# A selective-scan and mixture-of-experts layer: sigmoid from Tanh, shared slots on ScalarE and GpSimd, low part of x on GpSimd

**Profiler page.** How to read it: one execution, slowest core, us unless ns; L and a number is a source line. 1 busy time by engine, 2 the same in 40 slices (tenths; PEclk the granted TensorE clock), 3 DMA queues, 4 the chain that set the end, 5 groups by cost and what they waited for, 6 DMA issues and landing times.

```text
span 548.3 us, 7923 instructions
## 1 busy us (share of the span) xinstructions
PE 490.6 (89%) x1668; PEld 275.3 (50%) x1668; DVE 483.6 (88%) x1150; ACT 467.7 (85%) x922; POOL 472.2 (86%) x439
## 2 busy tenths in 40 slices
PE   2149699999899989999899989999899998999996
PEld 1025355564455544555455644565455644555552
DVE  3549699899999999999998999999999999989994
ACT  2768699898997999888998989889998989989872
POOL 2389989997899979999899978999799978979762
PEclk9999989999999999999999999999999999999999
DMA  8947776899768997898868897798868978788951
GB/s 200 308 158 266 252 262 204 303 336 304 267 223 306 304 312 220 264 364 298 284 204 308 328 320 230 236 366 273 305 216 264 375 290 271 233 308 332 375 186 39
DMA packets 65649, 149.32 MB, mean 272 GB/s; under 512 B 14048, under 2 KB 31040, under 8 KB 65600
## 3 DMA queue, kind: packets, MB, share of 16 engines
q1 hardware_dynamic: 63728, 147.07, 78.9%
q10 hardware_dynamic: 1872, 1.75, 1.0%
HBM read 143.03 MB, written 5.77 MB: 271 GB/s over the span
## 4 chain that ended last, share of the span: by engine, by line
POOL 44%; issue 25%; PE 14%; DVE 13%; DMA 2%; POOLq 1%; ACT 0%; SPq 0%; DVEq 0%; ACTq 0%
POOL yacc L552 16%; POOL bc_rows L543 8%; PE DN L1091 7%; POOL xn L449 4%; DVE g L837 3%; DVE relu L887 3%; DVE bc_rows L899 2%; PE U L1041 2%; PE U L1043 2%; PE U L1042 2%; DVE DC L947 2%; POOL xt L456 2%; POOL rstd L443 2%; POOL up_lo L515 1%; POOL rest L533 1%
## 5 line engine op out<-in xcount | busy, mean ns | idle before, releaser
L1091 PE MATMUL DN<-act,down 128*128 128x512 f32 x512 | 263.4, 597 | 1.4 <-ACT act L721 1.4
L721 ACT ACTIVATE act<-relu 128x512 f32<-128x512 f32 x272 | 169.0, 622 | 34.5 <-DVE relu L887 28.9
L887 DVE SCALAR_TENSOR_TENSOR relu<-U,gate_rows 128x512 f32<-128x512 f32 x256 | 173.9, 679 | 23.2 <-PE U L1043 10.0
L552 POOL TENSOR_TENSOR yacc<-yacc,bc_rows 128x512 f32<-128x512 f32 x120 | 154.0, 1283 | 40.2 <-DVE bc_rows L899 39.8
L1041 PE MATMUL U<-x_hi,up_hi 128*128 128x512 f32 x256 | 163.2, 638 | 23.3 <-DVE relu L887 22.1
L543 POOL TENSOR_TENSOR bc_rows<-dtx_all,bc_rows 128x512 f32<-128x512 f32 x128 | 164.8, 1288 | 0.4 <-DMA bc_rows<-bc_dram 0.4
L947 DVE TENSOR_TENSOR_SCAN DC<-DC,carry,bc_rows 128x512 f32<-128x512 f32 x96 | 123.0, 1281 | 0.0
L1091 PEld LDWEIGHTS DN<-act,down 128*128 128x128 f32 x512 | 95.9, 189 | 28.2 <-ACT act L721 5.9
L1041 PEld LDWEIGHTS U<-x_hi,up_hi 128*128 128x128 f32 x256 | 48.6, 190 | 109.2 <-DVE relu L887 77.7
L1043 PE MATMUL U<-x_hi,up_lo 128*128 128x512 f32 x256 | 102.0, 398 | 0.0
L1042 PE MATMUL U<-x_lo,up_hi 128*128 128x512 f32 x256 | 101.2, 395 | 0.0
(11 more groups left out here) (116 smaller groups left out, 491.9 us busy)
## 6 DMA issues: line engine op xcount, KB each, us to landing
bc_rows<-bc_dram SPq DMA_DIRECT2D x128, 512.0 KB, 5.8
gate_rows<-gate_dram SPq DMA_DIRECT2D x128, 512.0 KB, 5.6
xs<-in_L_attn_x SPq DMA_DIRECT2D x8, 256.0 KB, 5.3
down<-in_L_ffn_down_w SPq DMA_DIRECT2D x8, 256.0 KB, 4.9
xr<-in_L_attn_x SPq DMA_DIRECT2D x8, 256.0 KB, 9.1
rest_kept_dram<-rest SPq DMA_DIRECT2D x8, 256.0 KB, 6.4
out<-res SPq DMA_DIRECT2D x8, 256.0 KB, 4.4
dtx_all<-in_L_ffn_up_w SPq DMA_DIRECT2D x3, 512.0 KB, 5.9
```

The source lines that it names most:

```text
L552: g.tensor_tensor(yacc[:, c % 2, :], yacc[:, c % 2, :], c_rows[:, (c * N + n) % BUFS, :], ALU.add).then_inc(yacc_done, 1)
L721: a.activation(act_at(c, slot), relu[:, slot % 2, :], ACT.Square).then_inc(sq_done, 1)
L887: v.scalar_tensor_tensor(out=relu[:, slot % 2, :], in0=U[slot % 2][:, :], scalar=0.0, in1=gate_rows[:, k // 2 % SBUFS, slot % 2, :], op0=A ...
L1091: mm(DN[:, :], w, act_at(c, slot), start=slot == 0, stop=slot == SLOTS - 1).then_inc(down_done, 1)
```

**Starting point.**

| | before |
|---|---|
| time, median of 3 runs | 549.79 us (549.7 to 550.12) |
| the profiled execution: its own time, its span | 550.03 us, 548.3 us |
| busy: TensorE, VectorE, ScalarE, GpSimd | 490.6, 483.6, 467.7, 472.2 us |
| granted TensorE clock, mean | 0.993 |
| VectorE: x_lo L824, res L909 (512 columns) | 676, 677 ns |
| VectorE: picked L874, wsum L877 (256 columns) | 285, 420 ns |
| GpSimd: poly L462, ot L531, rest L533 | 1271, 1280, 1284 ns |
| GpSimd: rest L509, sfc L498 | 1043, 733 ns |
| ScalarE: zpos L640, zt from DN L725, bc_all L619 | 626, 598, 588 ns |
| ScalarE: sig1 L626, rootq L659, rootq L662 (256 columns) | 417, 417, 402 ns |

**Reference program.**

```python
xn = _layernorm(x)                              # x: (2, 2048, 128)
return x + attn(xn, ...) + ffn(xn, ...)

def attn(x, ...):                               # N = 16 states per channel
    dt = soft_clamp(softplus(x @ Wdt.T + bdt), 0.001, 0.1, 0.5)
    B, C = x @ WB.T, x @ WC.T
    dA = exp(soft_clamp(dt[..., None] * A, -8.0, 8.0, 0.5))
    # each step: h = dA * h + dt * B * x; h scaled where its norm is over 20
    # y = sum_n h * C + Dp * x

def ffn(x, ...):                                # 64 experts, top 8 of 4 groups
    scores = sigmoid(x @ router_w.T)
    # choice on scores + correction_bias; weights scores / (sum + 1e-20) * 2.5
    # routed = sum_e weight_e * (relu(x @ up_e) ** 2 @ down_e)
    shared = square(relu(x @ shared_up_w)) @ shared_down_w
    return routed + shared
```

**Modification.**

- The sigmoid comes from Tanh (`th = tanh(logit / 2)`): `sfc` and `2 * sigmoid` are two VectorE operations on `th`, in place of Exp, an addition of 1, reciprocals and an addition on GpSimd. The root's Newton step uses `inv` and `sig2`.
- Slots 0 and 1: relu by ScalarE from U, square by GpSimd in place.
- ScalarE normalizes x (`xn`) after the first chunk as well as for it, copies the transposed x twice (`x_hi`, `xt`), and GpSimd subtracts them for `x_lo`.
- Logits and B, C leave M in one copy; the logits' matmul, the transposes and the z matmul stand a slot later.
- softplus is computed as `ln(1 + exp(z))` on a clipped z; Abs, Relu and GpSimd's addition are gone.
- `rest = xt * dp + DN` is one VectorE operation from the bank, in place of ScalarE's copy of DN, a product and an addition on GpSimd; `ot` has one addition.

```diff
@@ GpSimd, prep
-                    g.tensor_tensor(rstd[:, :], vare[:, :], halves[:, :], ALU.pow).then_inc(rstd_ready, 1)
-                if slot == 1 and pc:
...
-                        i = g.tensor_scalar(xn[:, k, :], xs[:, k, :], mv[:, k, 0:1], rstd[:, k:k + 1],
-                                            ALU.subtract, ALU.mult)
+                    chain.then(g.tensor_scalar(shift[:, :], mv[:, :, 0], -1.0, None, ALU.mult))
+                    chain.then(g.tensor_tensor(rstd[:, :], vare[:, :], halves[:, :], ALU.pow))
+                    chain.wait(True)
+                    g.tensor_tensor(shift[:, :], shift[:, :], rstd[:, :], ALU.mult).then_inc(rstd_ready, 1)
...
-                    chain.then(g.tensor_tensor(xt[:, :], x_hi[:, par(pc)].bitcast(F32),
-                                               x_lo[:, par(pc)].bitcast(F32), ALU.add))
-                if slot == 17:
...
-                    g.tensor_tensor(poly[:, :], poly[:, :], zpos[:, :], ALU.add).then_inc(sp_ready, 1)
+                if slot == 5 and pc:
+                    pool.wait_ge(xhi_ready, pc + 1)
+                    pool.wait_ge(xt_ready, pc + 1)
+                    g.tensor_tensor(x_lo[:, par(pc)], xt[:, par(pc)], x_hi[:, par(pc)].bitcast(F32),
+                                    ALU.subtract).then_inc(xlo_ready, 1)
...
-                    g.tensor_tensor(rootq[:, :, :], rootq[:, :, :], sig1[:, :, :], ALU.mult).then_inc(roots_done, 1)
-                if slot == 21:
...
-                    g.tensor_tensor(root[:, :, :], root[:, :, :], rootq[:, :, :], ALU.mult).then_inc(roots_done, 1)
+                    chain.then(g.tensor_tensor(root[:, :, :], inv[:, :, :], sig2[:, :, :], ALU.mult))
+                    chain.wait(True)
+                    g.tensor_tensor(root2[:, :, :], root[:, :, :], inv[:, :, :], ALU.mult).then_inc(root_begun, 1)
...
-                if slot == 12:
...
-                    g.tensor_tensor(sfc[:, :, :], sig[:, :, :], cbias[:, :].unsqueeze(1).broadcast_to([P, KB, E]),
-                                    ALU.add).then_inc(sfc_ready, 1)
...
-                if slot == 28:
...
-                    g.tensor_tensor(rest[:, par(pc)], xt[:, :], dp[:, 0:1].broadcast_to([P, CT]),
-                                    ALU.mult).then_inc(rest_begun, 1)
@@ GpSimd, the output and the slots
-            def out_end(c, last=False):
...
-                    g.tensor_tensor(ot[:, :], ot[:, :], zt[:, :], ALU.add).then_inc(ot_ready, 1)
-
-                g.tensor_tensor(rest[:, par(c)], rest[:, par(c)], zt[:, :], ALU.add).then_inc(rest_done, 1)
+                g.tensor_tensor(ot[:, :], rest[:, :], yacc[:, c % 2, :], ALU.add).then_inc(ot_ready, 1)
...
+            def pool_square(c, slot):
...
+                    pool.wait_ge(relu_done, pool_slots(c, slot))
+                g.tensor_tensor(act_at(c, slot), act_at(c, slot), act_at(c, slot), ALU.mult).then_inc(pool_sq_done, 1)
...
+                if slot - 2 in BY_POOL:
+                    pool_square(c, slot - 2)
@@ ScalarE
+                if slot == 2:
+                    act_e.wait_ge(rstd_ready, pc + 1)
+                    for k in range(KB):
+                        i = a.activation(xn[:, k, :], xs[:, k, :], ACT.Identity, scale=rstd[:, k:k + 1], bias=shift[:, k:k + 1])
+                    i.then_inc(xn_ready, 1)
...
+                    if pc:
+                        a.activation(xt[:, par(pc)], M[:, :], ACT.Copy).then_inc(xt_ready, 1)
+                if slot == 8:
+                    act_e.wait_ge(lg_done, pc + 1)
+                    wait(act_e, bc_stored, 32 * pc)
+                    a.activation(bc_all[:, :], M[0:E + 2 * N, :], ACT.Copy).then_inc(bc_ready, 1)
+                if slot == 10:
+                    act_e.wait_ge(lgt_done, pc + 1)
+                    a.activation(th[:, :, :].rearrange("p k e -> p (k e)"), M[:, 0:KB * E], ACT.Tanh,
+                                 scale=0.5).then_inc(sig_tanh, 1)
                 if slot == 12:
+                    act_e.wait_ge(z_done, pc + 1)
+                    a.activation(zt[:, :], M[:, :], ACT.Relu, scale=-1.0, bias=zbias[:, 0:1]).then_inc(z_copied, 1)
+                if slot == 14:
                     act_e.wait_ge(z_copied, pc + 1)
-                    a.activation(wexp[:, :], zt[:, :], ACT.Abs).then_inc(act_prep, 1)
...
+                    a.activation(wexp[:, :], zt[:, :], ACT.Exp, scale=-1.0, bias=Z_TOP).then_inc(act_prep, 1)
...
+                if slot in BY_POOL:
+                    act_e.wait_ge(up_done, s + 1)
+                    wait(act_e, down_done, s - ABUFS + 1)
+                    a.activation(act_at(c, slot), U[slot % 2][:, :], ACT.Relu).then_inc(relu_done, 1)
+                    return
...
-            def dn_copy(c):
-                act_e.wait_ge(down_done, (c + 1) * SLOTS)
-                a.activation(zt[:, :], DN[:, :], ACT.Copy).then_inc(dn_copied, 1)
@@ VectorE
-                if slot == 5:
+                if slot == 5 and not pc:
                     dve.wait_ge(xhi_ready, pc + 1)
...
-                    i = v.reciprocal(sig[:, k, :], sig1[:, k, :])
...
+                if slot == 11:
+                    dve.wait_ge(sig_tanh, pc + 1)
...
+                    v.scalar_tensor_tensor(out=sfc[:, :, :], in0=th[:, :, :], scalar=0.5,
+                                           in1=cbiash[:, :].unsqueeze(1).broadcast_to([P, KB, E]),
+                                           op0=ALU.mult, op1=ALU.add).then_inc(sfc_ready, 1)
+                    v.tensor_scalar(sig2[:, :, :], th[:, :, :], ABOVE_MINUS_ONE, 1.0, ALU.max, ALU.add).then_inc(sig_ready, 1)
...
+                if slot == 20.5:
+                    dve.wait_ge(root_begun, pc + 1)
+                    v.scalar_tensor_tensor(out=root[:, :, :], in0=root2[:, :, :], scalar=-3.0, in1=root[:, :, :],
+                                           op0=ALU.add, op1=ALU.mult).then_inc(root_ready, 1)
...
-                    v.tensor_scalar(relu[:, slot % 2, :], U[slot % 2][:, :], 0.0, None, ALU.max).then_inc(gated_done, 1)
...
+            def rest_sum(c):
+                dve.wait_ge(down_done, (c + 1) * SLOTS)
...
+                v.scalar_tensor_tensor(out=rest[:, :], in0=xt[:, par(c)], scalar=dp[:, 0:1], in1=DN[:, :],
+                                       op0=ALU.mult, op1=ALU.add).then_inc(rest_done, 1)
...
+                    if slot == 3 and not first:
+                        rest_sum(c - 1)
@@ TensorE
-                if slot == 6:
+                if slot == 7:
                     pe.wait_ge(xlo_ready, pc + 1)
...
-                if slot == 8:
-                    pe.wait_ge(lg_copied, pc + 1)
+                if slot == 9:
                     pe.wait_ge(bc_ready, pc + 1)
...
-                if slot == 10:
-                    pe.wait_ge(sig_exp, pc + 1)
+                if slot == 11:
+                    pe.wait_ge(sig_tanh, pc + 1)
...
-                pe.wait_ge(sq_done, s + 1)
+                if slot in BY_POOL:
+                    pe.wait_ge(pool_sq_done, pool_slots(c, slot))
+                else:
+                    pe.wait_ge(sq_done, dve_slots(c, slot))
                 if slot == 0:
-                    wait(pe, dn_copied, c)
+                    wait(pe, rest_done, c)
```

More of the change, by code:

```diff
@@ L113, in layer_program @@
         bc_all = sb("bc_all", [E + 2 * N, CT])
+        logit = bc_all[0:E, :]
         bc_again = up_hi[0:2 * N, :].bitcast(F32)
         x_hi, x_lo = sb("x_hi", [P, 2 * CT], F32R), sb("x_lo", [P, 2 * CT], F32R)
-        rest = sb("rest", [P, 2 * CT])
+        rest = sb("rest", [P, CT])
         gate = sb("gate", [E, CT])
@@ L123, in layer_program @@
         stats, mv = sb("stats", [P, KB, 6]), sb("mv", [P, KB, 2])
[L124 to L128, removed]
+        vare, rstd, shift = sb("vare", [P, KB]), sb("rstd", [P, KB]), sb("shift", [P, KB])
+        xt = sb("xt", [P, 2 * CT])
+        zt, wexp, soft = sb("zt", [P, CT]), sb("wexp", [P, CT]), sb("soft", [P, CT])
+        th, sig2, sfc = sb("th", [P, KB, E]), sb("sig2", [P, KB, E]), sb("sfc", [P, KB, E])
         g8 = sb("g8", [P, KB * G, EG])
@@ L268, in layer_program @@
         TAKEN = -3.0e38
-        POOL_PREP = 6
+        GATED_LATER = set()
+        BY_POOL = set(range(SHP)) | GATED_LATER
+        POOL_PREP = 8
         class Chain:
@@ L290, in carries, with dve_slots, pool_slots, later_slots @@
             return N * full + (n + 1 if (c + 1) % CPB else 0)
-        def wait_read(eng, c, slot):
-            wait(eng, gated_done, c * SLOTS + slot + 1)
+        def dve_slots(c, slot):
+            c, slot = divmod(c * SLOTS + slot, SLOTS)
+            return c * (SLOTS - len(BY_POOL)) + sum(m not in BY_POOL for m in range(slot + 1))
+        def pool_slots(c, slot):
+            c, slot = divmod(c * SLOTS + slot, SLOTS)
+            return c * len(BY_POOL) + sum(m in BY_POOL for m in range(slot + 1))
+        def later_slots(c, slot):
+            return c * len(GATED_LATER) + sum(m in GATED_LATER for m in range(slot + 1))
+        def relu_at(c, slot):
```

(104 more changed lines are left out.)

147 lines of the change are left out of this document (55 added, 92 removed).

**After the run.** The edit cost 1.0% of the run time.

The kernel after takes 555.62 us (median of 4 runs, 554.1 to 557.36) against 549.95 us for the kernel before: ratio 1.0103, 95% interval 1.0089 to 1.0118. It is 1.0% slower. The profiled execution took 554.74 us, its span is 553.0 us, and the mean granted clock of TensorE fell from 0.993 to 0.979.

A forecast was written before the change was run, and what follows sets the result against it. VectorE was taken to set the order, with TensorE having only 3 us idle in a chunk. 549.8 minus near 10 (1.4 us in each of seven chunks) minus 1 gave about 539, stated as 540.0 us, range 532.0 to 549.0.

The forecast's parts named there:

- What bounds the kernel: Steady chunks: VectorE sets the order; TensorE's up-projection waited 42.5 us in four chunks for VectorE's gate operation.
- What is saved: Each of seven chunks: VectorE's net 2.4 us off, half to two thirds reaching the time, 1.4 us, near 10 in all.
- The failed step: VectorE's added work per chunk: three 256-column operations, about 1.0 us together, estimated from table values of 0.29 and 0.42.
- The first preparation: The serial chain before the first chunk: loses an Abs and a GpSimd addition, 1 us less.
- The rival named for the other side: GpSimd's queue: low part and squares delay logits and first down-projection; chunk grows 0.7 us net, 555 us; slower 0.10.

**Why the prediction of 540 us was wrong.**

The change was forecast to save 10 us (range 532 to 549) and cost 5.7: 549.95 us became 555.62, ratio 1.0103. The main cause is one VectorE operation of the change, the last step of the root over 256 columns (L881), which the prediction had in an estimate of "about 1.0 together" for three such operations. It reads two SBUF tiles while GpSimd works; it took 1.4 us instead of 0.42, in the slot where TensorE already waited for VectorE (this slot grew by 1.38 us), and the idle time of 2 us that it made was followed in five of seven chunks by a stretch of TensorE at 1.2 GHz. With one operand of it taken from PSUM instead, same place and size, the kernel took 543.6 us (ratio 0.9891 to before, interval 0.9862 to 0.992), 12.0 us less. That run multiplies by what the PSUM bank holds and not by the root, so it prices the operand and is not a usable kernel.

Point by point:

- **What bounds the kernel.** The prediction said that VectorE sets the order and that TensorE waits for it. That is true of a few slots only (a slot is the stretch of one 128-row up-projection, 34 in a chunk). The 42.5 us in four chunks that it read as TensorE's wait are the wait of the weight load, during most of which TensorE still computed; the matmul itself waited 10.3 us for VectorE, 2.6 us a chunk. Most slots take 1.56 us in both kernels, or 2.0 to 2.3 with the transposes and projections beside them; there TensorE has no gap, and VectorE's time is hidden. VectorE shows in the slots of the routing, 14 to 24.
- **What is saved.** Of 2.4 us less work on VectorE the prediction gave 1.4 us a chunk to the time. Slots 14 to 16, the first in which TensorE had waited after the reciprocals, fell from 6.54 to 5.08 us in each chunk: 1.46 us, and they take 5.08 us in every variant of the kernel after. That this meets the forecast 1.4 is in part luck: the forecast was a share of VectorE's net saving over the whole chunk, and this is the gross gain of three slots. No run took this saving apart.
- **The failed step: "three 256-column ones, about 1.0 together by my estimate".** They took 583, 417 and 1297 ns in the mean, 2.3 us; the first two were held up in the first chunk alone (1527 and 1368 ns) and took 0.45 and 0.28 us after it, while L881 was held up in seven of eight preparations. L881 alone added 1.38 us to slot 22 (2.54 to 3.92), which gives back nearly all of the saving. The estimate took durations of operations with one SBUF input (285 and 420 ns). It also spread the added time evenly over a chunk, while L881 stands right where TensorE was already idle for 0.73 us. Even unblocked it shows there: with its operand from PSUM slot 22 took 2.92 us, and a chunk 62.54 us for 63.40 before, 0.86 us less and not the forecast 1.4.
- **What was missing: the clock.** The prediction had no term for it. Slots 23 and 24 grew by 0.69 us in the mean (3.71 to 4.40) with no more work in them; in the second chunk the granted clock of the 4 us there is 0.57. Over the six chunks from the second on: 6 x (-1.46 + 1.38 + 0.69 + 0.15 in other slots) = 4.6 us; by the starts the six chunks take 380.4 us before and 385.0 after.
- **The first preparation.** 1 us less was forecast; the first chunk began 3.4 us earlier, and 1.4 to 2.9 us earlier in the three variants of the kernel after. But that chunk took 3.3 us longer. Slots 1 to 4 took 4.4 us more: TensorE waited 1.90 us for ScalarE's relu and 2.66 us for GpSimd's square of the shared slots, and a stretch at 1.2 GHz began just behind. Slots 14 to 16 took 5.8 us less; before the change TensorE was idle for 4.55 us there, with a stretch at 1.2 GHz around it. Slots 17 to 21 took 1.3 us more, and slots 22 to 24 took 2.9 us more by L881 and another such stretch. With the operand from PSUM slots 22 to 24 took only 0.8 us more than before and slots 1 to 4 still 4.3. The handoffs of the shared slots were not tried by themselves.
- **The rival named for the other side.** It was that GpSimd's queue delays the logits and the squares, 555 us. The number was met by luck, for it had every chunk grow by these handoffs: from the second chunk on the first 12 slots, where they stand, are 0.15 us longer in sum, 0.1 of it in slot 3. In the first chunk alone the waits it named did occur, with the 4.4 us in slots 1 to 4.

That the operation's length on VectorE is enough for the loss was shown by a control: with four operations that read PSUM (1.3 us together, none blocked) in its place, the kernel took 555.65 us (ratio 1.0083, interval 1.0066 to 1.01), with slot 22 at 3.86 us and five stretches at 1.2 GHz. VectorE's time there is exposed in the kernel before as well: with one more operation added to it at that point, 0.53 us long, it took 554.5 us for 550.1. Moving the step to GpSimd (551.1 us, 1.0014, interval 0.9997 to 1.0031) freed slot 22 (2.54 us) and made VectorE wait 1.31 us for GpSimd two slots later (slot 24 from 2.15 to 3.36 us).

What stays open is how much of the 12.0 us between 555.6 and 543.6 is the clock's alone: no run kept the idle time and held the clock. By the slots of the seven chunks, slot 22 gives 7.3 us and slots 23 and 24 give 5.0; the second figure is what the traces put beside the stretches at 1.2 GHz, and it is an inference.

**What to carry to other kernels.**

Price a change slot by slot: find the few places where the bounding engine already waits, take operations added there at full length and, elsewhere, at nothing, and look at the granted clock of the few us behind the longest idle time. An operation of VectorE with two SBUF inputs next to a busy GpSimd costs its own time plus nearly a whole GpSimd operation (here 1.4 us for 0.42), most surely where it uses a result of GpSimd, which then goes on with its next operation at once. With one operand from PSUM it took 0.42 us. What it costs to bring the right operand into PSUM was not measured, and no run tried L881 in another slot of VectorE.

**What the runs showed of the hardware.**

- A VectorE operation over two SBUF tiles and a GpSimd operation over SBUF did not run side by side here. The one that starts second lasts until the other is over: L881 took 424 ns with GpSimd quiet, and 1.35 to 1.49 us where it began 0.07 to 0.21 us into a GpSimd sum of 1.28 us, ending 0.28 us after it; with one operand from PSUM 410 to 423 ns beside the same sum. VectorE's product L909, with one input in PSUM and one in SBUF, took 673 to 692 ns in all 128 cases, in 72 of them with GpSimd busy beside it for at least nine tenths of that time. In the other order GpSimd's product took 1.46 us for 1.29. The Trainium skill (SBUF — State Buffer, section "Who interferes with whom") states this: a VectorE instruction with two SBUF inputs contends with a GpSimd instruction that reads SBUF, and issue order decides who blocks. The traces agree in both directions, with the numbers above. One SBUF input alone is no guarantee: the TENSOR_SCALAR L838 took 1368 ns the one time that it began 0.26 us into a GpSimd sum, and 279 to 289 otherwise, while the TENSOR_REDUCE L888 took 420 ns beside GpSimd in all eight preparations.
- TensorE fell to 1.2 GHz behind idle times of 1.94 to 2.41 us, with a busy stretch before and after: in five of seven cases in the kernel after and in five of seven in the control. Behind the idle times of slots 22 and 24 in the four other traces, 0.66 to 1.54 us, it did not fall from the second chunk on; in the first chunk of the kernel with the step on GpSimd it fell behind one of 2.10 us. It does not fall each time: four idle times of 1.99 to 2.06 us in the traces of the kernel after and of the control had 2.4 GHz behind them. In such a stretch a matmul of 0.39 us took 0.63. The Trainium skill (TensorE: Matmul & The Clock Gate, section "A second HAM failure mode: psum-queue depth-cycling") tells of a kernel whose clock goes to and fro between its two levels, because TensorE is idle briefly and often between groups of matmuls. These traces agree in so far as single idle times of about 2 us were enough; that it is the same mechanism is not shown.
- The kernel after and its three variants scatter more from run to run (554.1 to 557.36, 549.37 to 553.57, 542.6 to 545.59 and 554.15 to 555.98 us) than the kernel before beside the first of them (549.7 to 550.15). It does not go with the stretches at 1.2 GHz: the variant with four operations from PSUM has them in five chunks and scatters least. Its cause was not looked for.
